# Masks of causal attention scores: four together behind a double step's products, in place of two behind each step's

**Profile.** One profiled execution on the slowest core, in us unless ns is written; L12 is line 12 of the kernel. 1 busy time (PEld: TensorE's weight loads), 2 busy tenths in 40 slices (PEclk: granted clock), 3 DMA queues, 4 the chain that ended last, 5 costly groups with the idle time before them and its releaser, 6 DMA issues. The chain is left out here.

```text
span 492.5 us, 10316 instructions
## 1 busy us (share of the span) xinstructions
PE 441.0 (90%) x3824; PEld 240.8 (49%) x3824; DVE 359.2 (73%) x871; ACT 269.1 (55%) x494; POOL 210.2 (43%) x320
## 2 busy tenths in 40 slices
PE   7768669889998999899999999999899999989876
PEld 7557354434454545454545445554454444434355
DVE  7445237769779976998599959995998778777131
ACT  3212314456665676566746674767466865556721
POOL 3242786031645265627553664457354404013121
PEclk9969898779999999999989998999999999999997
DMA  7100165510043104220423041303230351000000
GB/s 176 33 22 1 32 171 140 155 41 23 3 129 109 44 24 130 82 72 23 130 63 91 23 113 53 96 16 95 60 115 3 93 160 30 3 23 3 2 21 21
DMA packets 40641, 32.33 MB, mean 66 GB/s; under 512 B 6952, under 2 KB 40104, under 8 KB 40488
## 3 DMA queue, kind: packets, MB, share of 16 engines
q1 hardware_dynamic: 39872, 31.15, 23.2%
q10 hardware_dynamic: 720, 0.53, 0.4%
HBM read 16.72 MB, written 14.68 MB: 64 GB/s over the span
## 5 line engine op out<-in xcount | busy, mean ns | idle before, releaser
L770 ACT ACTIVATE pt<-s_bank 128x512 f32<-128x512 f32 x320 | 176.1, 597 | 103.5 <-PE s_bank L1246 100.9
L1240 PE MATMUL s_bank<-q_aug,k_aug 62*128 62x384 bf16 (+3 forms) x512 | 108.4, 306 | 12.0 <-DMA q_aug<-m_rows 5.8
L1209 PE MATMUL s_bank<-k_aug,q_aug 60*128 60x384 bf16 (+3 forms) x512 | 106.8, 305 | 4.9 <-DMA k_aug<-k_dram 1.9
L972 DVE TENSOR_REDUCE bmax<-s_bank 128x4 f32<-128x512 f32 x128 | 81.2, 683 | 25.5 <-PE s_bank L1215 25.2
L1262 PE MATMUL o_bank<-pt,v_aug 128*32 128x512 f32 (+3 forms) x1024 | 90.8, 451 | 0.2 <-ACT pt L770 0.2
L966 DVE TENSOR_REDUCE negm<-s_bank 128x1 f32<-128x512 f32 x128 | 82.0, 681 | 11.4 <-PE s_bank L1215 11.3
L1246 PE MATMUL s_bank<-mq_b,mk_b 64*128 64x256 bf16 (+1 forms) x320 | 74.6, 254 | 0.0
L1215 PE MATMUL s_bank<-mk_b,mq_b 64*128 64x256 bf16 (+1 forms) x320 | 72.4, 254 | 0.0
L1209 PEld LDWEIGHTS s_bank<-k_aug,q_aug 60*128 60x128 bf16 x512 | 35.1, 95 | 73.2 <-issue 21.5
L1240 PEld LDWEIGHTS s_bank<-q_aug,k_aug 62*128 62x128 bf16 x512 | 34.4, 95 | 44.8 <-ACT pt L770 30.7
L968 DVE TENSOR_REDUCE negm<-s_bank 128x2 f32<-128x512 f32 x64 | 40.8, 678 | 13.8 <-PE s_bank L1215 13.8
(11 more groups left out here) (171 smaller groups left out, 728.1 us busy)
## 6 DMA issues: line engine op xcount, KB each, us to landing
q_dram<-qparts SPq DMA_DIRECT2D x48, 128.0 KB, 2.4
k_dram<-kparts SPq DMA_DIRECT2D x48, 128.0 KB, 2.4
q_aug<-q_dram SPq DMA_DIRECT2D x64, 96.0 KB, 2.4
k_aug<-k_dram SPq DMA_DIRECT2D x64, 96.0 KB, 2.5
x_in<-x SPq DMA_DIRECT2D x8, 256.0 KB, 3.0
q_aug<-m_rows SPq DMA_DIRECT2D x128, 2.0 KB
out<-dx_ffn SPq DMA_DIRECT2D x8, 256.0 KB, 2.3
k_aug<-aug_k SPq DMA_DIRECT2D x4, 112.0 KB
```

Source lines behind the costliest of these rows:

```text
L770: act.activation(pt[s % 2][:, a:a + T], s2_bank[i % 2][:], ACT.Exp).then_inc(exp_done, 1)
L972: dve.tensor_reduce(bmax[nxt][:, h].rearrange("p a c -> p (a c)")[:, 2:], bank[:].rearrange("p (j k) -> p j k", j=NT), AX.X, ALU.max).then ...
L1209: pe.matmul(s1_of(b, g, i)[:, col:col + cols], q_aug[p][row:row + NKEY, slot, q * P:(q + 1) * P], k_aug[p][row:row + NKEY, slot, 0:cols], ...
L1240: pe.matmul(s2_bank[i % 2][:, col:col + WIDTH[j]], k_aug[p][row:row + KROWS, slot, j * P:(j + 1) * P], q_aug[p][row:row + KROWS, slot, j * ...
```

**Old kernel.**

- time, median of 3: 500.94 us (496.52 to 501.32)
- profiled execution: 494.36 us, its span 492.5 us
- granted TensorE clock, mean: 0.956 of full speed
- TensorE busy: 441.0 us (90%)
- VectorE busy: 359.2 us (73%)
- ScalarE busy: 269.1 us (55%)
- GpSimd busy: 210.2 us (43%)

**Task.**

```python
x = x + attn_a(layernorm(x), Wr, Wk, Wv, Wo, decay, ln_w)
x = x + ffn(layernorm(x), W_r, W_k, W_v, mu_r, mu_k)
x = x + attn_b(layernorm(x), Wq, bq, Wk, bk, Wv, bv, Wo, bo)
x = x + ffn(layernorm(x), W_r, W_k, W_v, mu_r, mu_k)

# attn_b
scores = jnp.einsum('bhqd,bhkd->bhqk', q, k) * scale      # 16 heads, 8 channels each
scores = scores + _alibi_bias_causal(l, scores.dtype)[None]
attn = jax.nn.softmax(scores, axis=-1)
out = jnp.einsum('bhqk,bhkd->bhqd', attn, v)
```

**Modification.**

`scores` is now called once for both steps of a double step. It issues the products of the first step, then those of the second, and after them the masks of the first and of the second. Operands, widths, banks and waits are the same.

```diff
-            def scores(b, g, k):
-
-                unit = unit_at(k) if live(NG * b + g + 1) else None
-                passes = [(*slot, i) for i in range(N2) for slot in due(SLOT_STEP["second pass"] + i, b, g, k)]
-                for n in range(2):
-                    if unit is not None:
-                        first_pass(b, g, unit, n)
-                    for slot in passes:
-                        second_pass(*slot, n)
-                if unit is not None:
-                    mask_first_pass(b, g, unit)
-                for *_, i in passes:
-                    mask_second_pass(i)
+            def scores(b, g, steps):
+
+                units = {k: unit_at(k) if live(NG * b + g + 1) else None for k in steps}
+                passes = {k: [(*slot, i) for i in range(N2) for slot in due(SLOT_STEP["second pass"] + i, b, g, k)]
+                          for k in steps}
+                for k in steps:
+                    for n in range(2):
+                        if units[k] is not None:
+                            first_pass(b, g, units[k], n)
+                        for slot in passes[k]:
+                            second_pass(*slot, n)
+                for k in steps:
+                    if units[k] is not None:
+                        mask_first_pass(b, g, units[k])
+                    for *_, i in passes[k]:
+                        mask_second_pass(i)
...
                     if k % 2 == 0:
-                        scores(b, g, k)
-                        scores(b, g, k + 1)
+                        scores(b, g, (k, k + 1))
```

**After the run.** The edit cost 4.5% of the run time.

The changed kernel takes 521.38 us (519.58 to 522.28) against 498.73 us before: a ratio of 1.045, 95% interval 1.037 to 1.053, or some 22.7 us slower. The forecast was 506 us with a range of 499 to 514; the direction held and the size did not. Medians are over all executions, while the ratios and their intervals leave out those that took one to two per cent or more longer at a lower granted clock (of the kernel before, beside the first four experiments, three of seven: 503.31 to 504.73 us at 0.944 to 0.946, against 494.18 to 496.62 us at 0.950 to 0.960), so in the experiments a ratio can differ a little from the quotient of the two medians.

The account below looks back on a forecast made before the run. TensorE was taken as the bound, busy 441.0 of 492.5 us. Delays of 4.5 to 11 us, less what idle ScalarE time absorbs, were put at 5 us on 500.94 us: 506 us, range 499 to 514.

Parts of the forecast that it names:

- TensorE's own work is unchanged: Score products and masks on TensorE: no instruction added or removed, only masks moved; grouping closes no gap, so neutral.
- the released exponential is delayed by some 0.5 us in a tight double step: Where ScalarE is behind, first mask waits with second product; ScalarE idles 309.36 to about 309.85 us, some 0.5 us.
- half of such a gap is taken up again, and more by idle time elsewhere: Tight double steps: half of 0.3 to 0.5 us stays, 4.5 to 11 us summed, less what idle ScalarE time absorbs.
- 30 to 45 tight double steps: A third to a half of the 87 waits for an exponential, taken as second steps that are tight.
- The idle time of ScalarE that the forecast counted on as slack: ScalarE idle time elsewhere absorbs some of the 4.5 to 11 us; ScalarE waits 100.9 us for masks.

Follow-up runs that it names:

- the first four experiments: Against the kernel before (496.62 us): first-pass masks alone grouped 503.12; second-pass masks alone 518.81; first step's masks ahead of the waiting product 504.30; grouping undone from sequence 6 on 507.64.

**Why it came out so.**

**The cause.** TensorE takes the scores of two steps together, a double step. The change put the mask that finishes the first step's scores, and so lets ScalarE take their exponential, behind the second step's products. With two banks for these scores those products must wait for the exponential before. So ScalarE and TensorE, which had worked side by side, take turns: ScalarE finishes two exponentials, then stands idle while TensorE issues products and mask, then does the next two. With the masks of the second pass alone behind both steps' products the kernel took 518.81 us against 496.62 (ratio 1.048), as much as the whole loss of the change (1.045); with those of the first pass alone 503.12 us (ratio 1.015). ScalarE waited for these masks 112 times and 129.6 us, against 72 times and 100.9 us before; putting the first step's masks ahead of the waiting product brought the kernel to 504.30 us (ratio 1.018).

**That it is these waits and not a lower clock** is shown by two comparisons at nearly equal clock. The attention takes 32 groups of four heads, 0 to 31. From group 0 to group 24 (start of the transpose of each group's maxima) the kernel before and the changed kernel took (stretch, us, TensorE busy, clock, DMA share, GB/s):

```profile
82.78:384.79 302.01, 285.69 (x2588) 0.97 0.25 71
86.73:398.68 311.95, 290.85 (x2589) 0.97 0.24 68
```

That is 9.9 us more at the same granted clock. And with the second pass's masks alone behind both steps' products the profiled execution was 22.1 us longer than before (514.6 us against 492.5) at a mean clock of 0.953 against 0.956.

**That TensorE's own work is unchanged: right.** Double steps with four products and two masks of each pass took 0.76 us at the least in both traces, from their first product to the next other work. Issuing short masks together neither saved nor cost TensorE time there. TensorE's busy time still rose, from 441.0 to 459.6 us, mostly at a lower granted clock (0.931 over the span in place of 0.956).

**That the released exponential is delayed by some 0.5 us in a tight double step: right.** It was read off the trace of the kernel before as 309.36 to 309.85 us; in the double steps looked at after the change the gaps measured 0.57 us.

**That half of such a gap is taken up again, and more by idle time elsewhere: the step that failed.** The forecast multiplied 30 to 45 tight double steps by half of 0.3 to 0.5 us, and then added only 5 us for idle time of ScalarE that would absorb some, which is 0.11 to 0.17 us for each. The count was near: ScalarE's waits for these masks rose by 40. But they grew by 28.7 us, 0.7 us for each of the 40 added, as other waits lengthened too; and the 22.7 us of the loss are 0.57 us for each of the 40, the size of a whole gap and not a part of it (a part of that is the clock's, below, so the equality is partly chance). Where tight double steps follow each other nothing is taken up: eight exponentials went from 4.60 to 6.17 us. The idle time of ScalarE that the forecast counted on as slack lies elsewhere, in waits of up to 5.0 us between such runs, and does not help inside them.

**What the forecast left out: the end of the kernel.** One price was used for all double steps. The stretch from head group 24 on, the last two of the eight sequences, has tight double steps in series. Before the change, TensorE and its weight loads waited for an exponential 49 times from 385 us on, with 84 of the 320 exponentials, and 87 times in all. This stretch lost about as much as the 24 groups ahead of it: with the masks grouped only from there on the kernel took 506.53 us against 496.70, with the masks grouped only up to there 507.64 against 496.62.

**And the clock, at the end of the kernel.** The granted clock of TensorE was 1.00 from 405 to 445 us and 0.94 to the end before (the first block), and 0.91, 0.83 and 0.95 in the three stretches after:

```profile
405.00:445.00 40.00, 36.69 (x373) 1.00 0.09 24
445.00:492.00 47.00, 37.19 (x310) 0.94 0.04 12
```

```profile
405.00:445.00 40.00, 35.48 (x320) 0.91 0.26 74
445.00:485.00 40.00, 35.49 (x310) 0.83 0.03 8
485.00:520.00 35.00, 23.60 (x180) 0.95 0.06 16
```

The clock has two levels, 1.2 and 2.4 GHz, so 0.83 means a third of the stretch at the lower one. In the changed kernel TensorE and its weight loads waited 33.2 us for exponentials from 399 us to the end, against 18.0 from 385 us before, with the same 84 exponentials. By the rows above the clock withheld 3.6 + 6.8 + 1.8 = 12 us of full-speed time there, against 2.8 before (0.06 of 47 us); by this estimate at most 9 of the 14.1 us that the profiled execution lost from head group 24 on are the clock's, less where TensorE was not the one waited for. With the masks grouped only from there on, the same sum is 7 us (0.07 of 99.5) against 2.8: the clock can explain 4 of the 12.0 us by which that execution ended later, and the waits remain for the rest. How the loss of this stretch divides exactly was not separated by a run, and that the longer waits themselves brought the lower clock is not shown.

**Most of the delay at the start is not the change's.** The profiled execution was 3.95 us late at head group 0, and 1.25 us of it were there at the first score product of all (73.39 us in place of 72.14), before any instruction whose order changed. With the masks grouped up to head group 24 and in the old order from there on, the order of instructions up to head group 0 is the changed one too, and the delay there was 0.57 us. The granted clock of the first 85 us was 0.83 in the one and 0.88 in the other, against 0.90 before. So some 3 of the 28.0 us between the two spans differ from execution to execution; the medians lie 22.7 us apart.

**What stays open** is the 1.5% that the first pass's masks cost alone. In part VectorE waited longer for them (64.4 us against 50.3), and in part the granted clock was lower at the end (0.91 from 405 to 500 us, against 0.96); its size is uncertain too, as the interval reaches from 0.7 to 2.3%. Open too is the 1.8% that was left with the first step's masks ahead of the waiting product: the one product still ahead of the mask left a gap of 0.32 us in the double step looked at, and the clock was 0.89 in those 95 us. Neither was pursued. On top of the second pass's masks, those of the first add little: 521.38 us with both, 518.81 with the second alone.

**What to carry to other kernels.**

On an engine that works through its instructions in order, the instruction that releases a consumer should stand ahead of every instruction that waits for the same consumer; here, with two buffers, one such swap made two engines take turns, for 4.5%. Judge slack where it lies: an engine idle for 45% of the span can still run eight instructions without a gap on the path that sets the end. And price each stretch by itself, the fullest runs of the consumer first.

**Not expected of the hardware.**

- A mask of 0.27 us was no cheaper or dearer for standing beside three others; only its place in the order mattered. The consumer's start followed the end of the product ahead of the mask by 0.12 to 0.13 us (321.01 to 321.13 us; 425.97 to 426.10 us), although the mask wrote the other bank, was recorded as early as 320.63 and 425.59 us, and had its operands on the other half of the partitions.
- The granted clock was below full speed in a stretch where TensorE and ScalarE took turns, with gaps of about half a microsecond: with the masks grouped only at the end of the kernel it was 0.86 or 0.87 in windows of 12 us with 9.55 and 9.92 us busy, while with the old order there it stayed at 1.00 with 10.62 and 11.43 us busy. Those windows do not say what sets it: others had 0.99 with 10.44 us busy, and 0.86 with 10.63.
